# Two transformer blocks on eight cores: both pieces of a block's products with V in one step

**Trace summary.** One profiled execution on the slowest core, in us unless ns is written; L12 is line 12 of the kernel. 1 busy time (PEld: TensorE's weight loads), 2 busy tenths in 40 slices (PEclk: granted clock), 3 DMA queues, 4 the chain that ended last, 5 costly groups with the idle time before them and its releaser, 6 DMA issues.

```text
span 331.4 us, 5584 instructions; the slowest of 8 cores (327.1 to 331.4 us)
## 1 busy us (share of the span) xinstructions
PE 272.7 (82%) x2003; PEld 200.1 (60%) x2003; DVE 191.1 (58%) x399; ACT 146.7 (44%) x287; POOL 106.4 (32%) x85
## 2 busy tenths in 40 slices
PE   0608989989798898796799798889999988985896
PEld 0208846844444465385689797675555554775896
DVE  5292654776854976402855635876868865207431
ACT  1213531466355564745224045276666646635130
POOL 4750007548942900200412000849950002003120
PEclk9999995899999999999999989999999999999999
DMA  5962011225242013000000000044000000000011
GB/s 115 295 140 74 3 21 59 74 63 148 91 137 73 25 38 88 1 2 1 2 0 2 0 0 1 2 127 145 21 1 4 1 4 1 2 0 0 2 36 38
DMA packets 11594, 15.20 MB, mean 46 GB/s; under 512 B 3168, under 2 KB 8772, under 8 KB 11568
## 3 DMA queue, kind: packets, MB, share of 16 engines
q1 hardware_dynamic: 11568, 14.85, 16.2%
HBM read 14.12 MB, written 0.59 MB: 44 GB/s over the span
## 4 chain that ended last, share of the span: by engine, by line
PE 48%; issue 15%; DVE 14%; POOL 10%; ACT 6%; DMA 3%; SPq 3%; POOLq 0%; ACTq 0%; DVEq 0%
PE ps L582 15%; PE ps L770 7%; PE ps L706 5%; PE ps L724 4%; PE ps L688 4%; POOL w_fc L1189 3%; DVE mx L1056 3%; PE ps L667 2%; PE ps L583 2%; DMA w_stage<-L_cond_b_qkv 2%; POOL w_stage L1184 2%; PE ps L625 2%; PE ps L668 2%; SPq L535 1%; ACT uf L914 1%
## 5 line engine op out<-in xcount | busy, mean ns | idle before, releaser
L1056 DVE TENSOR_REDUCE mx<-ps 128x1 f32<-128x512 f32 x128 | 84.8, 684 | 39.3 <-PE ps L688 38.4
L880 ACT ACTIVATE probs<-ps 128x512 f32<-128x512 f32 x128 | 73.3, 591 | 54.0 <-PE ps L706 52.0
L706 PE MATMUL ps<-q_stack,k_stack 128*128 128x256 f32 x256 | 58.4, 312 | 4.9 <-ACT probs L880 4.3
L688 PE MATMUL ps<-k_stack,q_stack 128*128 128x512 f32 x128 | 53.5, 429 | 5.7 <-DVE mx L1056 4.2
L706 PEld LDWEIGHTS ps<-q_stack,k_stack 128*128 128x128 f32 x256 | 40.1, 189 | 27.2 <-issue 13.3
L724 PE MATMUL ps<-probs,v_sb 128*32 128x256 f32 x512 | 40.5, 391 | 1.6 <-ACT probs L880 1.6
L770 PE MATMUL ps<-w_fc,hid 128*128 128x288 f32 x216 | 31.1, 299 | 4.0 <-DVE hid L1113 2.3
L582 PE MATMUL ps<-hpost,w_fc 128*128 128x256 f32 x216 | 31.5, 286 | 1.6 <-DVE hpost L1024 1.6
L770 PEld LDWEIGHTS ps<-w_fc,hid 128*128 128x128 f32 x216 | 29.1, 188 | 5.3 <-POOL hid L1207 2.2
L688 PEld LDWEIGHTS ps<-k_stack,q_stack 128*128 128x128 f32 x128 | 24.7, 195 | 11.6 <-DVE mx L1056 5.5
L582 PEld LDWEIGHTS ps<-hpost,w_fc 128*128 128x128 f32 x216 | 28.3, 191 | 3.8 <-DVE hpost L1024 2.1
(11 more groups left out here) (136 smaller groups left out, 420.2 us busy)
## 6 DMA issues: line engine op xcount, KB each, us to landing
w_stage<-L_cond_W_fc SPq DMA_DIRECT2D x4, 576.0 KB
w_stage<-L_cond_fc_w SPq DMA_DIRECT2D x4, 576.0 KB
uf<-L_cond_ada_w SPq DMA_DIRECT2D x3, 576.0 KB
probs<-L_cond_W_ada SPq DMA_DIRECT2D x2, 576.0 KB
q_stack<-hid SPq DMA_DIRECT2D x64, 2.0 KB
w_stage<-L_cond_W_qkv SPq DMA_DIRECT2D x2, 432.0 KB
residual<-x SPq DMA_DIRECT2D x2, 288.0 KB, 7.0
uf<-L_cond_W_ada SPq DMA_DIRECT2D x1, 576.0 KB
```

The source lines that it names most:

```text
L688: mm(ps[:, :], q_stack[:, i, p, q0:q0 + P], k_stack[:, p, :], start=True, stop=True).then_inc(done, 1)
L706: last = mm(ps[:, HALF * a:HALF * (a + 1)], k_stack[:, p, P * kt:P * (kt + 1)], q_stack[:, i, p, :], start=True, stop=True)
L880: fn(probs[:, n % 2, t % GROUP, :], ps[:, :], ACT.Exp, scale=SCALE).then_inc(free, 1)
L1056: v.tensor_reduce(mx[:, G % MX_RING, qt, 2 * pp + i:2 * pp + i + 1], ps[:, :], AX.X, ALU.max, negate=True).then_inc(free, 1)
```

**Starting point.**

| | us |
|---|---|
| time, median of 3 runs (333.33 to 338.35) | 333.75 |
| time of the profiled execution | 333.18 |
| its span on the slowest core | 331.4 |
| TensorE busy, matmuls | 272.7 (82%) |
| VectorE busy | 191.1 (58%) |
| ScalarE busy | 146.7 (44%) |
| GpSimd busy | 106.4 (32%) |
| products with V (L724), TensorE busy | 40.5 |

**Task.**

```python
h = modulate(layer_norm(x), shift_msa, scale_msa)
q, k, v = split(h @ W_qkv + b_qkv)                # 16 heads of 18 columns
scores = einsum("bhqd,bhkd->bhqk", q, k) * 18 ** -0.5
attn = softmax(scores)
o = einsum("bhqk,bhkd->bhqd", attn, v)
x = x + gate_msa * (o @ W_proj + b_proj)
h = modulate(layer_norm(x), shift_mlp, scale_mlp)
x = x + gate_mlp * (gelu(h @ W_fc1 + b_fc1) @ W_fc2 + b_fc2)
```

**Change tried.** Both pieces of a block's products with V go to the step at which the second one stood: step 4n+6 (for the last block of a layer, step 65). Piece 0 is issued there and piece 1 right after it.

```diff
     for n in range(BLOCKS):
         for a in range(2):
-            at[min(GROUP * n + 5 + a, NS + a)].append(("pv", layer, n, a))
+            at[min(GROUP * n + 6, NS + 1)].append(("pv", layer, n, a))
         if n % 2:
             for off, kind in zip((7, 9, 10), ("o_out", "ot", "o_norm")):
```

**Effect.** Faster: a run takes 2.9% less time than it did.

The changed kernel takes 323.5 us (323.02 to 324.74, 4 runs) against 333.54 us before, a ratio of 0.9712 with a 95% interval of 0.9674 to 0.975. That is 10.0 us, where 3 us was forecast and the range ended at 326.5.

What follows compares the result with a forecast made beforehand. The prediction took TensorE to set the pace in attention. Joining pieces saves 6 to 9 us, new waits take back 3 to 6 us, net about 3 us off 333.54 us: 330.5 us, range 326.5 to 334.5.

Steps and rivals of the forecast that it cites:

- What bounds the kernel: Attention stage: TensorE sets the pace, busy 73.3 of 80 us in a second-layer stretch, against VectorE 50.2 and ScalarE 48.0.
- The saving of a joint: TensorE, pieces side by side: one entry and return saved, 0.19 us, plus up to 0.1; 6 to 9 us in 30 blocks.
- The waits taken off the saving: Four steps without a piece between them: TensorE waits for VectorE and ScalarE, 0.1 to 0.2 us a block, 3 to 6 us.
- The way in which the kernel would get slower: Doubled piece starves VectorE, each pair of blocks loses over 0.6 us net, near 341 us; slower by over 2%: 0.07.

**Why the prediction was wrong.**

The direction was right and the size a third of the measured one: 3 us forecast, 10.0 us measured, outside the range of 326.5 to 334.5 us.

**The main cause.** The measured gain is the saved switch between the wide score products and the narrow products with V, 0.34 us for each block whose two pieces now stand side by side. With one wide product put back between the pieces in 22 of the 32 blocks, and both still at the later step, each such step grew by 0.34 us, no other step of the repeating part of the second layer changed by more than 0.01 us, and the kernel went from 323.5 to 332.06 us, which gives back about 8 of the 10.0 us. The gain comes out nearly whole only because the pairs stand at a place that adds no waits on balance.

**What bounds the kernel: right.** The prediction had TensorE set the pace in attention. No engine's work changed, TensorE's alone was packed closer, and 9.0 of the 10.0 us came out of the two attention stages (85.7 to 82.0 us and 74.3 to 69.0 us from the first to the last step).

**The saving of a joint: right in kind, too small.** It was put at 0.19 us for one entry to the narrow products and one return, plus up to 0.1 us for the overlap of the second piece with the first: 0.2 to 0.3 us a block. Two pieces apart take 2 x 0.57 = 1.14 us, together 1.00 us, so the overlap alone is 0.14 us, and the whole 0.33 us. 30 blocks were joined (62 uninterrupted runs of narrow products became 32), and 30 x 0.34 is 10.2 us, where 6 to 9 was forecast. That this is also the gain of the whole kernel is in part luck, since attention gave 9.0 us of it.

**The waits taken off the saving: the step that failed.** The prediction charged 3 to 6 us for waits, since four steps now run without a narrow piece, and ScalarE (0.59 us a step) and VectorE (0.69 us) are slower than TensorE can then be (0.47 us). It took no account of waits that were there already and that the new place removes. The schedule repeats every eight steps. With the pieces left apart and only moved a step later, eight steps of the second layer take 7.82 us instead of 8.69, so the kernel before waited at least 0.87 us in them; the changed kernel takes 7.87 us and by the same reckoning waits at least some 0.73 us. So the waits fell by about 0.14 us in eight steps, where 0.2 to 0.4 us more were charged. In the first layer some new waits did come, as charged: TensorE's idle time for a maximum of VectorE grew from 0.72 to 1.58 us at one step and from 0.39 to 1.15 us at another, and its granted clock fell to half for a stretch on 5 cores where it had on 2, 0.9 us more a core by the estimate from the trace. That layer still gave 3.7 us for 15 joints, which at 0.34 us are 5.1, so that about 1.4 us came back in it, and nothing in the second (5.3 us).

The place matters because a narrow piece is time in which ScalarE and VectorE catch up: what counts is how much narrow work stands between a slow task of theirs and the next product that needs its bank. This reading rests on the traces of the two kernels with the pieces at other steps.

**The way in which the kernel would get slower: real, but at another place.** It was put near 341 us if the doubled piece starved VectorE and each pair of blocks lost over 0.6 us (for 15 pairs that is 9 us or more, so nearer 343). With the same pairs one step earlier, at step 4n+5, the kernel takes 339.49 us, 16 us more than at step 4n+6 with as many joints: there a copy of 1.20 us comes ahead of an exponential on ScalarE with nothing narrow on TensorE to cover it, and TensorE stands idle 0.81 us for it by the trace; in every second period it is VectorE that copies, and TensorE stands idle 0.85 us for a maximum. By the estimate from the trace, 3.4 of the 16 us are a granted clock of half for longer and on more cores.

**What stays open.** How much is put down to the joint and how much to the place depends on the order in which they are taken: the pieces left apart and only moved one step later already give 7.2 us (326.11 us), and joining at the earlier place gives none. Joining in the odd blocks alone gave 2.4 us and in the even blocks alone 4.9, against 10.0 together. In the second layer they add up (2.6 + 2.7 = 5.3 us), in the first they don't (0.4 + 2.0 against 3.7 us); there the clock fell to half on 7 cores with the odd blocks alone, 4 with the even ones, 5 with both and 2 before, and with the lost clock taken off, an estimate, they give 2.0 + 2.7 against 5.0 us. Each kernel's clock was seen in one profiled execution, and why it fell on one core and not on another is not shown.

**What to carry to other kernels.**

Put narrow products of the same shape (here 32 columns each) in one run, and price a cut by the starts of the rows: entry, return and tail, here 0.34 us together, and not by the durations. Before charging a change with new waits, count the waits that are there already, and look at which slow task each stretch of cheap TensorE work covers: the same pair one step earlier or later differed by 16 us, more than all the joints together. A control that also moves another engine's input is none: with the pairs kept whole but a wide score product put behind them, so that VectorE's maximum came 1.00 us later, the kernel took 333.45 us, as slow as with the pairs cut. Comparing step by step is what separated a price from a wait, and the granted clock of each core has to be looked at before what is left over is called a wait.

**What the runs showed of the hardware.**

The switch shows in the weight loads. In the kernel before, the load for the score product behind a piece starts with its product, at 241.94 us both, while between score products it starts 0.11 us ahead (243.87 against 243.98 us). The Trainium skill, in "TensorE: Matmul & The Clock Gate", section "The mechanism" of the part on packing small matmuls, says that a weight load is pulled ahead of products in flight where it goes to other row groups or to the background weight buffer; its list of what overlaps names the row groups alone. The products with V and the score products both use all 128 rows, so the late load behind a piece agrees with the list. For two score products in a row the list's rule does not hold, since there the load is ahead with the same rows; of the two conditions only the background buffer could allow it, and no run here shows that buffer. No run here took the 0.34 us apart any further.

A piece of eight products with V took 0.57 us from its start to the next product's, and sixteen in a row took 1.00 us, so that the second piece cost 0.43 us and 0.14 us is a tail that is paid once for each run of narrow products. At a granted clock of 0.50 the same sixteen were in work for 1.94 us instead of 1.07.
